# Rearranged buffers, root formula and VectorE order in a two-pass gated convolution with top-k experts

**Trace summary.** One profiled execution on the slowest core, in us unless ns is written; L12 is line 12 of the kernel. 1 busy time (PEld: TensorE's weight loads), 2 busy tenths in 40 slices (PEclk: granted clock), 3 DMA queues, 4 the chain that ended last, 5 costly groups with the idle time before them and its releaser, 6 DMA issues. The chain is left out here.

```text
span 3083.1 us, 75376 instructions
## 1 busy us (share of the span) xinstructions
PE 2505.4 (81%) x16595; PEld 2079.9 (67%) x16595; DVE 2589.4 (84%) x10539; ACT 1354.6 (44%) x3008; POOL 1748.8 (57%) x2714
## 2 busy tenths in 40 slices
PE   5888888888888886788988888888888888877726
PEld 4777777777777775576776767667767666756514
DVE  6888888888888882699999998898999999998951
ACT  3766666666666663233333333333333333333310
POOL 4766666666666663565555555555555555544420
PEclk9999999999999998899999999999999989898957
DMA  4888888878887774687887877777777767788806
GB/s 157 256 253 247 254 248 247 253 248 251 247 250 251 250 243 148 204 280 257 272 279 255 278 270 247 242 255 260 267 257 270 264 237 269 258 289 319 319 31 222
DMA packets 276120, 763.25 MB, mean 248 GB/s; under 512 B 45563, under 2 KB 78781, under 8 KB 275645
## 3 DMA queue, kind: packets, MB, share of 16 engines
q1 hardware_dynamic: 246844, 739.94, 72.3%
q10 hardware_dynamic: 28416, 19.09, 2.1%
q0 software_dynamic: 512, 0.53, 0.1%
HBM read 471.74 MB, written 287.70 MB: 246 GB/s over the span
## 5 line engine op out<-in xcount | busy, mean ns | idle before, releaser
L518 POOL TENSOR_SCALAR arena<-arena 128x128 f32<-128x128 f32 x1792 | 776.3, 449 | 391.5 <-DVE arena L825 391.5
L1309 PE MATMUL psum<-w_all,arena 128*128 128x192 f32 x4096 | 913.4, 328 | 0.1
L1306 PE MATMUL psum<-ident,arena 128*128 128x128 f32 x2048 | 566.9, 277 | 180.5 <-DVE arena L849 159.9
L584 POOL TENSOR_TENSOR arena<-arena 128x512 f32<-128x512 f32 x256 | 324.3, 1267 | 679.0 <-DVE arena L999 450.3
L1309 PEld LDWEIGHTS psum<-w_all,arena 128*128 128x128 f32 x4096 | 627.8, 194 | 36.2 <-ACT arena L660 0.4
L711 ACT ACTIVATE arena<-psum 128x1024 f32<-128x1024 f32 x256 | 261.9, 1023 | 885.6 <-PE psum L1379 876.5
L855 DVE BATCH_NORM_STATS2 arena<-arena 128x6 f32<-128x128 f32 x2048 | 532.8, 282 | 1.7
L1029 DVE BATCH_NORM_STATS2 arena<-arena 128x6 f32<-128x128 f32 x2048 | 505.2, 282 | 11.2 <-POOL arena L586 8.9
L1379 PE MATMUL psum<-w_exp,arena 128*128 128x64 f32 x4096 | 510.0, 280 | 0.0
L1379 PEld LDWEIGHTS psum<-w_exp,arena 128*128 128x128 f32 x4096 | 504.9, 201 | 0.0
L652 ACT ACTIVATE arena<-psum 128x512 f32<-128x512 f32 x512 | 305.8, 597 | 357.5 <-PE psum L1309 351.9
(11 more groups left out here) (187 smaller groups left out, 3123.2 us busy)
## 6 DMA issues: line engine op xcount, KB each, us to landing
arena<-in_x_dram SPq DMA_DIRECT2D x512, 512.0 KB, 4.5
gate_dram<-arena SPq DMA_DIRECT2D x256, 512.0 KB, 4.8
arena<-gate_dram SPq DMA_DIRECT2D x256, 512.0 KB, 5.8
out_dram<-arena SPq DMA_DIRECT2D x256, 512.0 KB, 3.1
arena<-aT_dram SPq DMA_DIRECT2D x128, 256.0 KB, 5.2
aT_dram<-arena SPq DMA_DIRECT2D x64, 256.0 KB, 3.1
b_flat<-in_L_ffn_weight_dram ACTq DMA_DIRECT2D x64, 256.0 KB, 5.5
b_flat<-in_L_ffn_weight_dram SPq DMA_DIRECT2D x32, 512.0 KB, 11.3
```

The lines of the kernel that those rows point to most:

```text
L518: norm = G.tensor_scalar(x_in[:, s, t], x_in[:, s, t], norm1[:, par, 0, i + t:i + t + 1], norm1[:, par, 1, i + t:i + t + 1], ALU.mult, ALU ...
L584: G.tensor_tensor(yg[:, s, 0:HT], yg[:, s, 0:HT], xg[:, s, 0:HT], ALU.add)
L1306: xt = PE.transpose(psum[:, half, t * P:(t + 1) * P], x_in[:, u % NX1, half * HT + t], ident[:, :])
L1309: pr = PE.matmul(psum[:, 2 + 2 * half + t // 2, at:at + 4 * C + CZ], xT1[:, half, t * P:(t + 1) * P], w_all[:, :], start=True, stop=True)
```

**Timings so far.**

| | us |
|---|---|
| median of 3 runs | 3087.32 |
| lowest and highest | 3082.12, 3098.08 |
| the profiled execution's own time | 3084.8 |
| its span | 3083.1 |
| TensorE busy | 2505.4 (81%) |
| VectorE busy | 2589.4 (84%) |
| ScalarE busy | 1354.6 (44%) |
| GpSimd busy | 1748.8 (57%) |
| HBM traffic | 759.44 MB, 246 GB/s |

**Computes.**

```python
def _L0_conv_ref(x, Wa1, ba1, Wa2, ba2, Wb1, bb1, Wb2, bb2, ln2_g, ln2_b, Wg, bg, Wz, bz):
    a = jax.nn.sigmoid((x @ Wa1 + ba1) * (x @ Wa2 + ba2))          # C = 16 channels
    b = jax.nn.sigmoid((x @ Wb1 + bb1) * (x @ Wb2 + bb2))
    g = jax.nn.sigmoid(x @ Wg + bg)                                # 128 channels
    z = jnp.einsum('bikc,bkjc->bijc', a, b)
    return g * (_ln(z, ln2_g, ln2_b) @ Wz + bz)

x = x + _L0_conv_ref(_ln_c(x), ...)
t = _to_tokens(x)
t = t + _L0_ffn_ref(_ln_t(t), ...)
# _L0_ffn_ref: logits = t @ gate_w.T + gate_b for 64 experts, softmax over all tokens,
# the top 8 tokens of each expert pooled, one gelu MLP per expert, its output added to those 8 tokens
```

**Change tried.** The two passes stay. In the first, ScalarE copies all four projections into `proj` (two buffers) in place of half of them into `p1`; VectorE makes one product a group from `proj` into a single `prod` in place of two half products from PSUM into a double one, at one place in its order; TensorE waits for the copy in place of the product. The inverse root is a product of two quadratics in place of two chained steps, one operation shorter; the first pass's chain is 14 operations for two groups, before it was 16, and adds of 1.0 move into ScalarE's copy. In the second pass the first two operations of the chain, and the last of the chain before, stand between the two gated multiplies; VectorE's order is maximum, index, scaling of the logits, in place of maximum, scaling, index; and z is taken at the end of even groups, before it was in odd ones. `w_z` is stored in DRAM at the start and read back ahead of the second pass.

```diff
-SEED_GAIN = 0.703952253
-SEED_STEP = 2.38924456
-STEP_GAIN = 0.375 * SEED_GAIN
-ROOT_UNIT = 1.0 / (ROOT_CZ * STEP_GAIN) ** 2
-UNIT = 1.0 / STEP_GAIN ** 2
+ROOT_GAIN = 0.76283453
+ROOT_A = (-2.0 * 1.68908173, 1.68908173 ** 2 + 0.69757253 ** 2)
+ROOT_B = (-2.0 * 0.35966216, 0.35966216 ** 2 + 0.97660152 ** 2)
+ROOT_UNIT = 1.0 / (ROOT_CZ * ROOT_GAIN) ** 2
+UNIT = 1.0 / ROOT_GAIN ** 2
...
-CH1 = 15
-CH2 = 13
-CH3 = 13
+CH1 = 13
+CH2 = 12
+CH3 = 12
...
+    w_z_dram = nc.dram_tensor("w_z_dram", (P, HT, CZ), F32, kind="Internal").ap()
...
-        w_z = sb("w_z", [P, HT, CZ])
...
-        p1 = carve(2, HT, 2 * C)
-        prod = carve(2, GT, 2 * C)
+        proj = carve(2, GT, 4 * C)
+        prod = carve(2 * C, GT)
         at_out = carve(HT, P)
         st1 = carve(2, 2 * GT, 6)
-        tmp1 = carve(5, 2 * GT)
+        tmp1 = carve(4, 2 * GT)
...
+        w_z_made = carve(HT, CZ)
...
+        w_z = carve(HT, CZ)
...
+            sp.dma_start(w_z, w_z_dram).then_inc(w_z_back, 16)
...
+            act.wait_ge(weights_ready, 1)
+            act.dma_start(w_z_dram, w_z_made).then_inc(w_z_parked, 16)
...
                             act.wait_ge(proj_ready, 2 * m + half + 1)
+                            if isinstance(m, int) and m == 0 and half == 0:
+                                act.wait_ge(w_z_parked, 16)
                             if half == 0:
                                 since(act, g_stored[v % 4], (chunk_of(r, u, 1) * (U1 // 4) + v // 4) * 16)
                                 act.sem_inc(act_gate, 1)
                             A.activation(g_out[:, v % 4, half * HT:(half + 1) * HT].rearrange("p (b t) c -> p b t c", b=2),
                                          banks[:, :, :, 4 * C:], ACT.Sigmoid).then_inc(g_ready, 1)
-                            since(act, prod_ready, 2 * (m - 1) + half + 1)
-                            A.activation(p1[:, half].rearrange("p (b t) c -> p b t c", b=2),
-                                         banks[:, :, :, 0:2 * C], ACT.Copy).then_inc(p1_ready, 1)
+                            if half == 0:
+                                since(act, prod_ready, m - 1)
+                            A.activation(proj[:, v % 2, half * HT:(half + 1) * HT].rearrange("p (b t) c -> p b t c", b=2),
+                                         banks[:, :, :, 0:4 * C], ACT.Copy).then_inc(p1_ready, 1)
                         if valid(n):
                             act.wait_ge(xt_psum, 2 * n + half + 1)
                             since(act, proj_ready, 2 * (n - 1) + half + 1)
-                            A.activation(xT1[:, half], psum[:, half, :], ACT.Copy).then_inc(xt_ready, 1)
+                            A.activation(xT1[:, half], psum[:, half, :], ACT.Copy, bias=1.0).then_inc(xt_ready, 1)
                     m, v = n - 2, (u - 2) % U1
                     if valid(m):
-                        act.wait_ge(prod_ready, 2 * m + 2)
+                        act.wait_ge(prod_ready, m + 1)
                         rm = chunk_of(r, u, 2)
                         act.wait_ge(at_psum, 4 * rm + 4)
                         act.sem_inc(act_gate, 1)
                         blk, g = group_at(m)
                         A.activation(ba_all[:, bass.ds(blk, 2), :, bass.ds(g * GT, GT)],
-                                     prod[:, v % 2].rearrange("p t (w c) -> p w c t", w=2), ACT.Sigmoid).then_inc(ab_ready, 1)
+                                     prod.rearrange("p (w c) t -> p w c t", w=2), ACT.Sigmoid).then_inc(ab_ready, 1)
...
-            def root_op(i, v, y, t):
+            def root_op(i, v, y, t, q):
 
                 if i == 0:
                     return V.tensor_scalar(t.bitcast(I32), v.bitcast(I32), 1, None, ALU.arith_shift_right)
...
                 if i == 2:
                     return V.tensor_tensor(t, y, y, ALU.mult)
                 if i == 3:
-                    return V.scalar_tensor_tensor(t, t, -1.0, v, ALU.mult, ALU.mult)
+                    return V.tensor_tensor(t, t, v, ALU.mult)
                 if i == 4:
-                    return V.scalar_tensor_tensor(y, t, SEED_STEP, y, ALU.add, ALU.mult)
+                    return V.scalar_tensor_tensor(q, t, ROOT_A[0], t, ALU.add, ALU.mult)
                 if i == 5:
-                    return V.tensor_tensor(t, y, y, ALU.mult)
+                    return V.scalar_tensor_tensor(t, t, ROOT_B[0], t, ALU.add, ALU.mult)
                 if i == 6:
-                    return V.scalar_tensor_tensor(t, t, SEED_GAIN ** 2, v, ALU.mult, ALU.mult)
-                if i == 7:
-                    return V.scalar_tensor_tensor(t, t, -10.0 / 3.0, t, ALU.add, ALU.mult)
-                return V.scalar_tensor_tensor(y, t, 5.0, y, ALU.add, ALU.mult)
-
-            def spread_op(i, st, tmp, eps):
+                    return V.scalar_tensor_tensor(y, q, ROOT_A[1], y, ALU.add, ALU.mult)
+                return V.scalar_tensor_tensor(y, t, ROOT_B[1], y, ALU.add, ALU.mult)
+
+            def spread_op(i, st, tmp, eps, square=0):
 
                 if i == 0:
                     return V.tensor_tensor(tmp[:, 0], st[:, :, 1], st[:, :, 4], ALU.subtract)
                 if i == 1:
                     return V.scalar_tensor_tensor(tmp[:, 1], st[:, :, 2], CZ * eps, st[:, :, 5], ALU.add, ALU.add)
                 if i == 2:
-                    return V.scalar_tensor_tensor(tmp[:, 0], tmp[:, 0], ROOT_UNIT * CZ / 4.0, tmp[:, 0], ALU.mult, ALU.mult)
-                return V.scalar_tensor_tensor(tmp[:, 1], tmp[:, 1], ROOT_UNIT, tmp[:, 0], ALU.mult, ALU.add)
-
-
-            def norm_op(i, r, u, par, base):
-
-                st, y, shift = st1[:, par], norm1[:, par, 0], norm1[:, par, 1]
-                if i < 2:
-                    spread_op(i, st, tmp1, EPS_C).then_inc(chain1, 1)
-                elif i == 2:
-                    V.tensor_tensor(tmp1[:, 2], st[:, :, 1], st[:, :, 4], ALU.add).then_inc(chain1, 1)
-                elif i < 5:
+                    return V.scalar_tensor_tensor(tmp[:, square], tmp[:, 0], ROOT_UNIT * CZ / 4.0, tmp[:, 0], ALU.mult, ALU.mult)
+                return V.scalar_tensor_tensor(tmp[:, 1], tmp[:, 1], ROOT_UNIT, tmp[:, square], ALU.mult, ALU.add)
+
+
+            def norm_op(i, par, base):
+
+                st, y, mean = st1[:, par], norm1[:, par, 0], norm1[:, par, 1]
+                if i > 1:
                     dve.wait_ge(chain1, base + i)
                     dve.sem_inc(dve_gate, 1)
-                    spread_op(i - 1, st, tmp1, EPS_C).then_inc(chain1, 1)
-                elif i < 14:
-                    dve.wait_ge(chain1, base + i)
-                    dve.sem_inc(dve_gate, 1)
-                    root_op(i - 5, tmp1[:, 1], y, tmp1[:, 3]).then_inc(chain1, 1)
-                elif i == 14:
-                    dve.wait_ge(chain1, base + i)
-                    dve.sem_inc(dve_gate, 1)
-                    V.scalar_tensor_tensor(tmp1[:, 2], tmp1[:, 2], -0.5, y, ALU.mult, ALU.mult).then_inc(chain1, 1)
+                if i < 3:
+                    spread_op(i, st, tmp1, EPS_C, 2).then_inc(chain1, 1)
+                elif i == 3:
+                    V.scalar_tensor_tensor(mean, tmp1[:, 0], 0.5, st[:, :, 4], ALU.mult, ALU.add).then_inc(chain1, 1)
+                elif i == 4:
+                    spread_op(3, st, tmp1, EPS_C, 2).then_inc(chain1, 1)
+                elif i < 13:
+                    root_op(i - 5, tmp1[:, 1], y, tmp1[:, 3], tmp1[:, 2]).then_inc(chain1, 1)
                 else:
-                    dve.wait_ge(chain1, base + i)
-                    dve.sem_inc(dve_gate, 1)
-                    V.tensor_scalar(shift, tmp1[:, 2], 1.0, None, ALU.add).then_inc(norm_ready, 1)
+                    V.scalar_tensor_tensor(mean, mean, -1.0, y, ALU.mult, ALU.mult).then_inc(norm_ready, 1)
...
-                    def product(m, v, half):
+                                norm_op(i, par, base)
+
+                    def product(m, v):
                         if valid(m):
-                            dve.wait_ge(p1_ready, 2 * m + half + 1)
-                            since(dve, ab_ready, m - 1)
+                            dve.wait_ge(p1_ready, 2 * m + 2)
+                            since(dve, ab_ready, m)
                             dve.sem_inc(dve_gate, 1)
-                            banks = psum[:, 2 + 2 * half:4 + 2 * half, 0:2 * (4 * C + CZ)].rearrange(
-                                "p b (t c) -> p b t c", t=2)
-                            V.tensor_tensor(prod[:, v % 2, half * HT:(half + 1) * HT].rearrange("p (b t) c -> p b t c", b=2),
-                                            banks[:, :, :, 2 * C:4 * C],
-                                            p1[:, half].rearrange("p (b t) c -> p b t c", b=2), ALU.mult).then_inc(prod_ready, 1)
+                            V.tensor_tensor(prod.rearrange("p w t -> p t w"), proj[:, v % 2, :, 2 * C:4 * C],
+                                            proj[:, v % 2, :, 0:2 * C], ALU.mult).then_inc(prod_ready, 1)
...
-                    product(n - 7, u - 7, 1)
```

(95 more changed lines are left out.)

**Forecast.** The prediction took TensorE's 3.81 us a group as the first pass's new floor and VectorE as pacing the second. From 3087 us it took 110 and 100 and added 3: 2880 us, range 2810 to 2985.

**Outcome.** Faster: a run takes 5.6% less time than it did.

The changed kernel takes 2915.52 us (median of four runs, 2909.01 to 2919.03) against 3085.85 us for the kernel before (3082.12 to 3098.08, also four runs; the 3087.32 us of the page before are the median of three of them). The ratio is 0.9439, with a 95% interval of 0.9406 to 0.9472: 5.6% faster. The profiled execution took 2909.01 us, its span is 2907.3 us.

A forecast was written before the change was run, and what follows sets the result against it.

The forecast's parts named there:

- The first pass, forecast 110 us: First pass: a group goes from 4.48 to 4.05 us, 0.43 us over 256 groups, 110 us less.
- a ring: First pass: TensorE idles 91 us of 600, nearly all for VectorE's PSUM-reading product, which idles 64 us for ScalarE's copy.
- One step missed outright: First pass: VectorE loses one of two 286 ns starts (about 0.15 us) and two of sixteen statistics operations (0.15 us).
- The second pass, forecast 100 us: Second pass: VectorE sets the pace at 6.59 us a group; about 0.4 us less over 256 groups, 100 us.
- The removed root operation: Second pass: one root operation in a pair goes, 0.19 us, or 0.09 us a group.
- The step that failed: Second pass: L795 between the gated multiplies meets GpSimd's adds less, 0.22 us a group; spreading the chain's tail, about 0.1.
- The order of maximum, index and scaling: Second pass: VectorE's new order of these three is worth nothing while VectorE is bound.
- Parking w_z in DRAM: Whole kernel: storing w_z in DRAM adds some 3 us once.
- The way to slower: First pass: single product tile puts ScalarE's 667 ns sigmoid in series, 170 us more, kernel 3160 us; slower had chance 0.06.

**Why the prediction was right, and where it missed.**

The prediction was 2880 us, in a range of 2810 to 2985; 2915.5 us was measured. The direction and most of the size were right: 170 us came of 207.

**The main cause.** The change is faster chiefly because TensorE, in the first pass, refills a PSUM bank once ScalarE has copied it out, and no longer waits for VectorE's product. With the old product path put back whole into the changed kernel it took 3004.9 us (ratio 0.9738, 0.9712 to 0.9765, against 0.9439 of the change), the first pass ended at 1164.2 us in place of 1055.8, and TensorE's idle time for the product was 89.2 us of 600 again, where it was 86.9 before the change and none after it. That is 92 us of the 170 by the ratios, 108 in the pass itself by the traces. The run put back copy, products and waits together, so it shows what the path is worth; that the wait carries it is read from the traces. It is not a lighter VectorE, which is busy 3.74 us a group with the old path and 3.81 with the new, nor the shorter chain, which stayed in and left the first pass within 4 us of what it was before the change. The second cause is the root formula, one operation shorter: alone in the kernel before it gave 3017.0 us, a ratio of 0.9785 (0.9757 to 0.9813), 66 us. What is left, about 12 us, is VectorE's order in the second pass and the rest, hardly more than the intervals allow. The new product path without the shorter chain was not measured.

**The first pass, forecast 110 us, measured 113.** The prediction read a ring, PSUM bank to copy to product to bank, from 91 us of TensorE's idle time in 600, and said that cutting it would bring a group from 4.48 to 4.05 us; it came to 4.06. The closeness is in part luck: 4.05 was not added up, but chosen as an allowance of 0.24 us over the 3.81 us for which TensorE was busy, and what fills that gap after the change, 0.31 us a group of TensorE's idle time, mostly for ScalarE's copy of the transposed tiles, was not in the prediction. One step missed outright: VectorE was to lose about 0.3 us a group, half of that by making one product for two. The product of 256 takes 621 ns against 2 x 286, and VectorE is busy 562.77 us of 600 at 4.06 us a group, 3.81 us, hardly less than 3.84. The product became long because it is written across its tile, with 32 bytes between neighbours: written in order it takes 416 ns. It mattered little: the time then was 2909.8 us, the first pass 6 us shorter; TensorE, busy 93% of it either way, probably holds the pass as well.

On such writes the Trainium skill, SBUF — State Buffer, section Door 1: The DMA port swizzle, says that accesses which cross to a new 16-byte line each time pay a penalty. The pair of 621 ns with the 32-byte steps and 416 ns in order agrees in direction.

**The second pass, forecast 100 us, measured 62.** The total hides two misses that go opposite ways.

The removed root operation was priced at its 0.19 us of busy time, 24 us in all. Alone it brought 64 us in this pass (1684.2 to 1619.9 us). It stood in a tail in which each operation starts 0.32 us after the one it depends on, though it lasts 0.17, so it cost 0.32 us a pair, 41 us in all. The last 23 us are open. Over 1550 us of the pass the maximum waited 19 us in the kernel before, for the transposed logits or for nothing the profile shows, and with the formula alone 1.9 us (the scaling behind it 6.6); and the mean granted clock rose from 0.94 to 0.96. Why, and which came first, is not shown.

The step that failed is the new order's: leaving GpSimd's additions alone for 0.22 us a group and spreading the tail for 0.1 was to bring 82 us. With the old order put back into the changed kernel it took 2920.5 us (ratio 0.9473, 0.9447 to 0.9499), 10 us more by the ratio, with intervals that overlap. What holds the first operation of the chain up was read correctly, its price was not quite: it fell from 646 to 320 ns, where the price assumed about 190. A timeline of the kernel before shows one instance of the hold.

```profile
2001.76 1.26 POOL L586 TENSOR_TENSOR arena<-arena 128x512 f32<-128x512 f32 x1
...
2002.16 0.91 DVE L795 TENSOR_TENSOR arena<-arena 128x16 f32<-128x16 f32 x1
...
2003.00 0.17 DVE L797 SCALAR_TENSOR_TENSOR arena<-arena 128x16 f32<-128x16 f32 x1
```

VectorE's operation on 128x16 takes 0.91 us, where its shortest in this trace takes 0.17, and ends at 2003.07 us, 0.05 us after GpSimd's addition ends. The Trainium skill, SBUF — State Buffer, section SBUF: two separate sides, calls the port pair that VectorE and GpSimd share an exclusive lock, taken by a VectorE operation with two inputs in SBUF against a GpSimd operation that reads SBUF; the trace agrees.

Most of the gain was given back as waits: over the second pass VectorE is busy 34 us less with the new order (1485.2 us against 1519.5) and idle 21 us more (137.3 against 115.9). It comes to the statistics before GpSimd's addition is ready (19.4 us in 1550 us of the pass, 4.4 with the old order), and it idles 23.7 us at the multiply that takes z, where the old order idles none; 6.7 of these end with TensorE's product. In the timeline of the changed kernel such a wait (L925) sits in the middle of the chain:

```profile
2003.04 0.17 DVE L795 SCALAR_TENSOR_TENSOR arena<-arena 128x16 f32<-128x16 f32 x1
2003.78 0.42 DVE L925 TENSOR_TENSOR b_flat<-psum,b_flat 128x256 f32 x1 [0.57 <-issue]
2004.12 0.17 DVE L797 SCALAR_TENSOR_TENSOR arena<-arena 128x16 f32<-128x16 f32 x1
```

"Issue" names no releaser, so what ends this wait of 0.57 us is not settled by the trace.

**The order of maximum, index and scaling** was priced at nothing. With the index search alone put back behind the scaling the kernel took 2915.5 us (ratio 0.9467, 0.9444 to 0.9490, against 0.9439, 0.9406 to 0.9472), no measurable difference. Right.

**Parking w_z in DRAM** was priced at 3 us. TensorE's first transposes start at 35.8 us after and at 35.9 us before, and the stretch between the passes is 1.2 us shorter: it costs nothing that shows, though no run left it out alone.

**The way to slower** was that the sigmoid and the product, with a single tile between them, come in series. They do, where TensorE must wait for the product: with that wait alone put back the product waited 184 us of 600 for the sigmoid, and the kernel took 3634.5 us. In the change the product idles 0.1 us of 600; ScalarE waits 154.8 us for it, but has the time, being busy for 73%.

**What to carry to other kernels.**

When an accumulator bank passes through two engines before it is free, copy it out whole with the first and let the producer wait for that copy alone. The producer's idle time bounds the gain from above: TensorE idled 0.68 us a group at its transposes and the group became 0.42 us shorter, while 0.31 us of idle time stayed, now mostly behind ScalarE's copy of the transposed tiles. Price an operation at the end of a dependent chain by the distance between starts, not by its duration. Price a reordering by what the engine will meet earlier at its new pace: an operation that is held up less is worth its saving only if what the engine comes to next is ready earlier too.

**What the runs showed of the hardware.**

- A VectorE multiply of 128x256 float32 whose output steps by 32 bytes took 621 ns, and 416 ns with the output in order. ScalarE's sigmoid of the same tile took 658 ns when it read across and 417 ns when it read in order: here the side that strides pays.
- Dependent VectorE operations on 128x16 start 0.32 us apart and last 0.17 us. Between statistics of 128x128 one costs less: in the kernel with the root formula alone eight statistics in a row take 1.65 us, so they start 0.19 us apart, and with one such operation between each two they start 0.32 us apart, 0.13 us for each operation.
- The same VectorE operations take longer where GpSimd is busier: the two integer operations of the chain took 276 and 267 ns in the first pass before and 291 and 280 ns after, with GpSimd busy 68 and 83% of it, and 181 to 182 ns in the second pass, with GpSimd busy 56 and 57%. No run changed GpSimd's work alone.
- TensorE's granted clock fell after TensorE had idled. In the changed kernel with VectorE's old order in the second pass, TensorE idled 3.3 us from 1806.5 us on; the clock was 1.00 up to 1807 us, 0.80 from 1807 to 1810 and 0.50 (the 1.2 GHz level) from 1810 to 1819, while TensorE was fully busy again, and 0.99 from 1819 to 1822.
